# A new table of places for a software-pipelined transformer layer on one core

## What was changed

Only the numbers of the table change; no step is added, removed or given to another engine. The steps that the text speaks of, and their neighbours on GpSimd:

```diff
 PLACES = {
...
-    "gather": dict(Pool=-50.53),
-    "embed": dict(Pool=-40.59),
+    "gather": dict(Pool=-45.14966),
+    "embed": dict(Pool=-36.35669),
...
-    "rstd1": dict(Pool=-19.1),
-    "norm1": dict(DVE=-19.45),
-    "affine": dict(Pool=-14.18),
-    "residual": dict(Pool=-8.33),
-    "stats2": dict(DVE=-15.49),
-    "aggregate2": dict(DVE=-14.35),
-    "rstd2": dict(Pool=-12.77),
-    "norm2": dict(DVE=-11.97),
+    "rstd1": dict(Pool=-20.07159),
+    "norm1": dict(DVE=-21.62913),
+    "affine": dict(Pool=-14.70669),
+    "residual": dict(Pool=-10.39685),
+    "stats2": dict(DVE=-16.06665),
+    "aggregate2": dict(DVE=-15.616),
+    "rstd2": dict(Pool=-12.45069),
+    "norm2": dict(DVE=-12.73421),
...
-    "split_q": dict(Pool=-3.43),
-    "split_k": dict(Pool=1.12),
-    "stack": dict(SP=14.84),
-    "scores": dict(PE=0.32),
-    "weights": dict(ACT=1.23, DVE=1.14),
-    "turn": dict(PE=2.9),
-    "evacuate": dict(ACT=2.56, DVE=3.17),
-    "mix": dict(PE=7.65),
-    "recip": dict(DVE=18.5, Pool=21.94),
+    "split_q": dict(Pool=-3.382),
+    "split_k": dict(Pool=0.37401),
+    "stack": dict(SP=-4.46441),
+    "scores": dict(PE=-0.29063),
+    "weights": dict(ACT=1.2426, DVE=1.08212),
+    "turn": dict(PE=2.50407),
+    "evacuate": dict(ACT=3.2083, DVE=3.50905),
+    "mix": dict(PE=7.03043),
+    "recip": dict(DVE=17.88372, Pool=20.88652),
...
-    "rstd3": dict(Pool=27.77),
-    "norm3": dict(DVE=25.0),
+    "rstd3": dict(Pool=31.03283),
+    "norm3": dict(DVE=27.85198),
...
-    "match_top": dict(DVE=33.66),
-    "number_matches": dict(DVE=34.63),
-    "find_first": dict(DVE=36.04),
-    "choose": dict(DVE=38.49),
-    "name_expert": dict(Pool=48.3),
-    "rank": dict(PE=38.71),
+    "match_top": dict(DVE=34.98636),
+    "number_matches": dict(DVE=35.25276),
+    "find_first": dict(DVE=35.73559),
+    "choose": dict(DVE=35.97722),
+    "name_expert": dict(Pool=37.40075),
+    "rank": dict(PE=38.26159),
...
-    "jump": dict(DVE=43.45),
-    "carry": dict(DVE=46.0),
-    "position": dict(DVE=43.78),
-    "next_row": dict(DVE=46.61),
-    "next_limit": dict(Pool=59.28),
-    "pick_rank": dict(DVE=43.89),
-    "sum_rank": dict(DVE=46.21),
-    "place": dict(DVE=46.41, Pool=50.68),
+    "jump": dict(DVE=44.97315),
+    "carry": dict(DVE=44.67135),
+    "position": dict(DVE=46.88019),
+    "next_row": dict(DVE=48.57522),
+    "next_limit": dict(Pool=49.13877),
+    "pick_rank": dict(DVE=48.40933),
+    "sum_rank": dict(DVE=49.49528),
+    "place": dict(DVE=50.15709, Pool=52.93385),
 }
```

More of the change, by code:

```diff
@@ L37 @@
 PLACES = {
-    "ids": dict(SP=-55.9),
-    "gather": dict(Pool=-50.53),
-    "embed": dict(Pool=-40.59),
[L41 to L49, removed]
@@ L50 @@
-    "aggregate1": dict(DVE=-23.32),
-    "rstd1": dict(Pool=-19.1),
-    "norm1": dict(DVE=-19.45),
-    "affine": dict(Pool=-14.18),
-    "residual": dict(Pool=-8.33),
-    "stats2": dict(DVE=-15.49),
-    "aggregate2": dict(DVE=-14.35),
-    "rstd2": dict(Pool=-12.77),
-    "norm2": dict(DVE=-11.97),
[L59 to L62, removed]
@@ L78 @@
-    "aggregate3": dict(DVE=22.98),
-    "rstd3": dict(Pool=27.77),
-    "norm3": dict(DVE=25.0),
[L81 to L84, removed]
-    "match_top": dict(DVE=33.66),
-    "number_matches": dict(DVE=34.63),
-    "find_first": dict(DVE=36.04),
-    "choose": dict(DVE=38.49),
-    "name_expert": dict(Pool=48.3),
-    "rank": dict(PE=38.71),
-    "take_rank": dict(DVE=38.98),
-    "over": dict(DVE=39.16),
@@ L93 @@
[L93 to L99, removed]
-    "jump": dict(DVE=43.45),
-    "carry": dict(DVE=46.0),
-    "position": dict(DVE=43.78),
-    "next_row": dict(DVE=46.61),
-    "next_limit": dict(Pool=59.28),
-    "pick_rank": dict(DVE=43.89),
-    "sum_rank": dict(DVE=46.21),
-    "place": dict(DVE=46.41, Pool=50.68),
+    "ids": dict(SP=-63.88491),
@@ new lines @@
+    "gather": dict(Pool=-45.14966),
+    "embed": dict(Pool=-36.35669),
+    "embed_turn": dict(ACT=-37.54829, PE=-37.28802),
+    "tok_qk": dict(ACT=-35.47195, PE=-36.25401, DVE=-33.97014),
+    "tok_v": dict(PE=-34.60842, DVE=-33.62399),
+    "tok_scores": dict(PE=-34.11351),
+    "tok_softmax": dict(DVE=-32.70942, ACT=-32.263),
+    "tok_turn": dict(ACT=-31.58658, PE=-32.2327, DVE=-28.87599),
+    "tok_mix": dict(PE=-29.78052, DVE=-29.05498),
+    "tok_out": dict(PE=-28.60041, DVE=-27.93234),
@@ new lines @@
+    "stats1": dict(DVE=-25.92234),
+    "aggregate1": dict(DVE=-25.32701),
+    "rstd1": dict(Pool=-20.07159),
[6 more added lines that the diff above has]
+    "norm2": dict(DVE=-12.73421),
+    "norm_turn": dict(PE=-12.36074, ACT=-12.6121),
+    "project_q": dict(ACT=-10.45917, PE=-11.35717, DVE=-8.39454),
+    "project_k": dict(PE=-9.3103, ACT=-8.21932, DVE=-5.42853),
@@ new lines @@
+    "project_v": dict(ACT=-6.29698, PE=-6.72953),
+    "split_q": dict(Pool=-3.382),
[7 more added lines that the diff above has]
+    "recip": dict(DVE=17.88372, Pool=20.88652),
+    "take_mix": dict(ACT=18.97314),
+    "recip_turn": dict(PE=19.09323),
+    "scale_mix": dict(DVE=19.44819),
@@ new lines @@
+    "out2": dict(PE=19.83054),
+    "hidden_rows": dict(DVE=21.50278),
+    "stats3": dict(DVE=21.77277),
+    "aggregate3": dict(DVE=22.3535),
+    "rstd3": dict(Pool=31.03283),
+    "norm3": dict(DVE=27.85198),
+    "router_turn": dict(ACT=29.49514, PE=29.20933),
+    "logits": dict(PE=31.61636),
+    "add_bias": dict(DVE=33.02168),
+    "find_top": dict(DVE=34.06331),
+    "match_top": dict(DVE=34.98636),
+    "number_matches": dict(DVE=35.25276),
+    "find_first": dict(DVE=35.73559),
+    "choose": dict(DVE=35.97722),
@@ new lines @@
+    "name_expert": dict(Pool=37.40075),
+    "rank": dict(PE=38.26159),
+    "take_rank": dict(DVE=38.97432),
+    "over": dict(DVE=39.43487),
+    "fresh": dict(DVE=39.99116),
+    "fresh_two": dict(DVE=40.85312),
+    "beyond": dict(DVE=40.0373),
+    "diagonal": dict(DVE=41.88893),
+    "spread": dict(DVE=42.51757),
+    "before": dict(PE=43.46918),
+    "gap": dict(DVE=43.99205),
+    "jump": dict(DVE=44.97315),
+    "carry": dict(DVE=44.67135),
+    "position": dict(DVE=46.88019),
+    "next_row": dict(DVE=48.57522),
```

## The computation

```python
h = tok_ref(x, ...)                    # embedding, one attention head of 128, residual, layer norm
h = h + attn_ref(layernorm(h), ...)    # 16 heads of 16, ALiBi, causal softmax, output product
h = h + ffn_ref(layernorm(h), ...)     # router, argmax, one of 32 experts (256 -> 64 -> 256, relu)

# inside attn_ref, for each head
scores = q @ k.T / sqrt(16) + slope * (key - query)
weights = softmax(where(causal, scores, -inf))
y = weights @ v
# inside ffn_ref
routed_idx = argmax(x_flat @ router_w.T + router_b)
out = y_all[routed_idx, arange(n)]     # y_all: relu(relu(x w1 + b1) w2 + b2) of every expert
```

## Where the time went without the edit

| | before |
|---|---|
| median of 3 runs | 2214.45 us (2212.36 to 2215.21) |
| profiled execution, time / span | 2213.21 / 2211.5 us |
| TensorE busy | 2062.9 us (93%) |
| VectorE busy | 2002.2 us (91%) |
| ScalarE busy | 1691.8 us (77%) |
| GpSimd busy | 1359.1 us (61%) |
| chain that ended last | PE 60%, DVE 19%, issue 11%, ACT 4%, POOL 3%, DMA 2% |

### Its profile

The page is one execution under the profiler, slowest core; times in us unless marked ns, Lnnn a source line. Parts: engine busy times, 40 slices in busy tenths (PEclk is TensorE's granted clock), DMA queues, the critical chain, the costliest instruction groups (busy, mean ns, idle before and its releaser), DMA issues.

```text
span 2211.5 us, 62676 instructions
## 1 busy us (share of the span) xinstructions
PE 2062.9 (93%) x16710; PEld 1652.3 (75%) x16710; DVE 2002.2 (91%) x8424; ACT 1691.8 (77%) x6113; POOL 1359.1 (61%) x1849
## 2 busy tenths in 40 slices
PE   4899999999999999999999999999999999839997
PEld 3687777777777777777777877777777777627775
DVE  3699999999999999999999999999999999945664
ACT  1688888888888888888888888888888888816775
POOL 4556666666666666666666666666666665426776
PEclk9999999999999999999999999999999999969999
DMA  8555544444544444444545444455554443424674
GB/s 211 78 83 88 85 81 81 78 79 81 88 88 85 80 81 78 79 81 88 88 88 83 77 80 79 79 88 88 88 79 82 75 71 65 69 56 138 206 212 143
DMA packets 195740, 206.02 MB, mean 93 GB/s; under 512 B 36663, under 2 KB 183102, under 8 KB 195393
## 3 DMA queue, kind: packets, MB, share of 16 engines
q1 hardware_dynamic: 175426, 151.11, 39.5%
q0 software_dynamic: 19968, 50.90, 9.0%
HBM read 45.53 MB, written 59.90 MB: 48 GB/s over the span
## 4 chain that ended last, share of the span: by engine, by line
PE 60%; DVE 19%; issue 11%; ACT 4%; POOL 3%; DMA 2%; SPq 0%; DVEq 0%; POOLq 0%; ACTq 0%
PE ps_t L1217 12%; PE ps_b L1126 12%; PE ps_y L1233 9%; PE ps_a L1133 8%; DVE sc L876 4%; ACT pr L684 3%; PE ps_b L1160 3%; PE ps_s L1210 3%; PE ps_c L1120 3%; POOL out_dram L606 3%; DVE onehot L954 3%; PE ps_a L1175 2%; DVE h L804 2%; DVE xhat L822 2%; PE ps_s L1209 2%
## 5 line engine op out<-in xcount | busy, mean ns | idle before, releaser
L684 ACT ACTIVATE pr<-sc,nmax 128x128 f32<-128x128 f32 (+1 forms) x2048 | 908.3, 447 | 125.5 <-DVE nmax L876 117.0
L876 DVE CUSTOM_DVE_ANT_0 sc<-ps_s,alibi 128x128 f32<-128x128 f32 (+1 forms) x2048 | 642.0, 349 | 13.3 <-PE ps_s L1210 5.6
L1217 PE MATMUL ps_t<-ident,pr 128*128 128x128 f32 x3072 | 523.7, 279 | 7.1 <-ACT pr L684 3.9
L1217 PEld LDWEIGHTS ps_t<-ident,pr 128*128 128x128 f32 x3072 | 357.5, 143 | 75.4 <-issue 25.6
L684 ACT ACTIVATION_READ_ACCUMULATOR pr<-sc,nmax 128x1 f32 x2048 | 392.2, 192 | 0.0
L694 ACT ACTIVATE w_room<-ps_t 128x384 f32<-128x384 f32 x512 | 247.5, 483 | 97.4 <-PE ps_t L1217 97.4
L887 DVE COPY w_room<-ps_t 128x384 f32<-128x384 f32 x512 | 282.7, 552 | 9.0 <-PE ps_t L1217 4.3
L1210 PE MATMUL ps_s<-kst,qst 96*128 96x256 bf16 x1024 | 277.5, 271 | 0.0
L1209 PE MATMUL ps_s<-kst,qst 96*128 96x128 bf16 x1024 | 227.0, 222 | 8.2 <-DMA kst<-part 5.7
L523 POOL TENSOR_TENSOR xb<-x,tok_bias 128x512 f32<-128x512 f32 x64 | 81.5, 1273 | 236.6 <-DVE h L804 236.5
L1233 PE MATMUL ps_y<-w_room,vpad 128*32 128x256 f32 (+1 forms) x4096 | 220.2, 333 | 0.7 <-ACT w_room L694 0.7
(11 more groups left out here) (186 smaller groups left out, 5032.0 us busy)
## 6 DMA issues: line engine op xcount, KB each, us to landing
qst<-part SPq DMA_DIRECT2D x384, 128.0 KB
kst<-part SPq DMA_DIRECT2D x384, 128.0 KB
alibi<-rows_dram SPq DMA_DIRECT2D x160, 132.0 KB, 2.6
rows_dram<-blank SPq DMA_DIRECT2D x60, 264.0 KB
rows_dram<-blank SPq DMA_DIRECT2D x1, 5280.0 KB
x<-in_tok_emb_dram,ids POOLq DMA_INDIRECT x128, 5.6
rows_dram<-h,place_i POOLq DMA_INDIRECT x128, 2.5
w_room<-in_w_dram SPq DMA_DIRECT2D x1, 2048.0 KB
```

The costliest lines, as they stand in the source:

```text
L684: last = s_.activation(pr[h % 2][:, c0:c1], sc[h % 2][:, c0:c1], ACT.Exp, bias=nmax[:, h % 2, t:t + 1], scale=-1.0, accum_out=sums[s.par][ ...
L876: last = v.tensor_tensor_reduce(out=sc[h % 2][:, c0:c1], in0=ps_s[h % 2][:, c0:c1], in1=alibi[:, head_of(h), c0:c1], scale=-(DH ** -0.5), ...
L1217: last = m.transpose(ps_t[h % 2][:, i * P:(i + 1) * P], pr[h % 2][:, i * P:(i + 1) * P], ident[:])
```

## On the chip

Faster: a run takes 3.9% less time than it did.

The kernel takes 2126.62 us (2124.36 to 2128.76), 0.9608 of the time before, 95% interval 0.9591 to 0.9624: 87 us less. The profiled execution's span is 2127.0 us.

What follows compares the result with a forecast made beforehand. Two full queues in turn, TensorE and VectorE, bound the steady part, about 29.4 us a sequence. Of 2.4 us VectorE stretching less than half counted, 1.1 us a sequence, 70 us: 2145 us, 2090 to 2205 in 8 of 10 cases.

Steps and rivals of the forecast that it cites:

- Part of VectorE's busy time is not work: Steady part: VectorE steps are stretched in GpSimd's shadow, together 2.4 us a sequence, at most 150 us over 64 sequences.
- Most of the stretching goes: New VectorE places fall in a hole of GpSimd's list or beside indirect DMAs, freeing most of 2.4 us a sequence.
- the three parts of the sum: VectorE's stretching per sequence: `beyond` 0.91 us, `onehot` 0.77, the normalisation that writes `xf` 0.69; together 2.4 us.
- TensorE is nearly as full and loses no work, so less than half is won, 1.1 us: Steady part: TensorE, 29.37 of 30 us busy, limits the gain to about 1.1 us a sequence, 70 us.
- The slower ending that was named: An in-order queue waits for a late result, above all VectorE's normalisations for GpSimd's root: 2253 us; chance of slower 0.16.

## Afterwards

### Why the prediction was right, and where its reason failed

**The main cause.** In the steady part TensorE no longer waits: a sequence takes 28.01 us in place of 29.41, and the chain of waits there is TensorE's own products from end to end. As far as the runs can tell, the larger part of that goes with the order in which the engines' lists run, the smaller with VectorE being held up less by GpSimd. With GpSimd's wide operations cut in four, which leaves every list as it is and shortens what VectorE runs into, the old table took 2187.4 us and the new one 2125.9: 61 of the 87 us remain. The same cut gave the old table 26 us and the new one nothing. The split isn't exact. In the old table the cut operations leave some stretching (two steps still take 0.49 us where 0.22 would do) and lengthen the first normalisation, `xhat`, which stands on the chain of waits there, by 0.2 to 0.3 us a sequence: up to 20 of the 61 us may be that and not the order. They also make GpSimd's work longer.

**Time and direction: right.** 2145 us was forecast, 2126.6 measured; 70 us of gain forecast, 87 measured. That the size came out so near is in part luck: the forecast had all of it from shorter VectorE steps, which gave 26 us by themselves.

**"Part of VectorE's busy time is not work": right.** VectorE's step `beyond` fell from 1137 to 246 ns, `onehot` from 996 to 224, once they no longer began in one of GpSimd's operations. In the old table with GpSimd's operations cut in four, `beyond` took 236 ns and `onehot` 488. The Trainium skill, page "SBUF — State Buffer", section "Who interferes with whom", says that a VectorE instruction with two SBUF inputs contends with a GpSimd instruction that reads SBUF, and of the shared port pair that whoever comes first holds it for the whole instruction. The trace agrees: before, `beyond`, with two inputs, ended 0.08 us behind GpSimd's subtraction, in which it had begun.

**"Most of the stretching goes": half right.** Two of the three parts of the sum went, and so did one that the sum had left out: the second normalisation, `xn`, fell from 592 to 406 ns, twice a sequence. The third part of the sum, 0.69 us for the normalisation that writes `xf`, stayed: 55.3 us in 36 sequences, against 26.4 for the same work in `xhat`; and a subtraction, `over`, rose from 187 to 674 ns. By the places alone it couldn't be told which step would start in which operation. One of the two steps said to fall beside indirect DMAs, `pick_rank`, did so (it writes `place_m`, 192 ns); the other, `position`, began at 1025.60 us, 0.04 us ahead of the addition of beta.

**"TensorE is nearly as full and loses no work, so less than half is won, 1.1 us": this is the step that failed.** It made the whole gain a share of VectorE's stretching. Shortening the stretching alone gave 26 us, 0.4 us a sequence. And the limit was read from TensorE's busy time, 29.37 of 30 us, as if that were work: its own work is 28.0 us a sequence, and the 1.4 us on top went in waits. Only about half of it shows as idle time (0.63 of 30 us); the rest stands in products that took longer, as the first attention's four score products did (1.10 us in the chain behind their wait before, 0.87 without one), and a busy share counts that as work. The chain of waits had shown it: 60% TensorE before, 83% after. The Trainium skill, page "Perfetto Trace Analysis", section "Identifying the Most-Contended Engine", calls the busy share of matrix products no good measure of how close a kernel is to the peak, since they are pipelined, and points to the busy share of the weight loads, among others. The trace agrees: the loads rose from 23.90 to 24.99 us of 30, by 4.6%, close to the 5% by which the sequence got shorter (29.41/28.01). The term that the sum lacked is TensorE's waiting in its list.

**Where in the order.** One such place is shown. In the new table the product with `wv` stands ahead of the first attention's scores, where TensorE would wait for VectorE's k part; moved behind them, with VectorE's copy of its result moved along, the kernel took 2159.8 us, 33 more; the chain then went through that wait and through VectorE's list ahead of it, with the stretched `xf` in it, so the price holds for the two together. But the reverse doesn't hold: the same product moved ahead in the old table with GpSimd's operations cut took 2198.8 us against 2187.4, because the next step then waited for v; with that wait filled too it was 2189.6, where the scores still began late (1.10 us in the chain, as before) and the transposes of the weights waited longer for ScalarE. Which places carry the 61 us stays open beyond this.

**The slower ending that was named did not come, but it is real.** It was said that a new place could make a list wait for a late result. Four VectorE steps moved out of GpSimd's way in the old table did that: 2284.5 us, 71 more, with two other steps stretched to 1.1 and 1.3 us and TensorE waiting 1.1 us a sequence for `qkT` where it had been 0.3.

### What to carry to other kernels

When several in-order engines are nearly full, read the slack of one from the chain of waits, not from its busy share: a chain that keeps leaving the engine means waits, and here the order without them was worth more, by the runs, than the shorter steps. A table of places is one solution as a whole: of the five runs that moved one step or a few out of a wait or a hold-up, none gained any time, and the wait or the stretching showed up on another. Where VectorE is held up by GpSimd's long operations and GpSimd has time left, cutting those operations in pieces can shorten the hold-up without touching the order: 26 us in the old table, nothing in the new one.

### What was not expected of the hardware

- A stretched VectorE step costs by what stands behind it, not by its length. About 0.8 us a sequence at `xf` cost nothing in the new table: shortening it left 2125.9 us. With 0.47 us at `beyond`, which the chain of waits then ran through, and one more product moved there, a sequence took 0.37 us more.
- Four GpSimd operations of 128x128 took 1.7 to 1.8 us where one of 128x512 took 1.17 to 1.27 on average; in the old table GpSimd was 22.7 us busy of 30 instead of 19.3. The new table with them took the same time as without.
- In both runs that moved VectorE steps out of GpSimd's operations, the stretching came back on other steps: 1263 ns at `place_m` and 1098 at `position` in the old table, 1087 at `beyond` in the new one.
